# Attention with a row-maximum pass: the score banks of that pass regrouped, in a Trainium2 kernel

## What was changed

The ring of the attention phase has two banks in place of three. Since uses alternate between the heads, each head now has one bank of its own, and a coarse score of a head waits until the one before of the same head was read. The turn no longer takes its place in the ring: it has a bank of its own, `turned`. On VectorE, the wait for the last maximum but one (`max_read, count - 2`) stays only for the first and the last block of a batch. The projection phase keeps a ring of three under another name. The places in MAX_SLOTS are unchanged.

```diff
-RING = 3
+EARLY_RING, RING = 3, 2
...
             ring = ctx.enter_context(nc.psum_tensor("p2_ring", [P, RING, CH], F32))
+            turned = ctx.enter_context(nc.psum_tensor("p2_turned", [2 * QB, P], F32))
...
                 for b, (first, blocks) in enumerate(BATCHES):
-                    if b == LAST:
-                        uses.append(("turn", tile + 1))
                     if taking(tile, b):
                         uses += [("max", tile, b, i, h) for i in range(blocks - 1) for h in (1, 0)]
-            uses.append(("turn", TILES + 1))
...
                 def bank_free(*use):
 
-                    if place[use] < RING:
-                        return
-                    kind, tile, *which = uses[place[use] - RING]
-                    if kind == "turn":
-                        wait(pe, r_copied, min(tile + 1, TILES))
-                        wait(pe, den_read, tile - 1)
-                    else:
-                        wait(pe, max_read, taken(tile, *which))
+                    if place[use] >= RING:
+                        _, *which = uses[place[use] - RING]
+                        wait(pe, max_read, taken(*which))
...
                     wait(pe, den_ready, tile - 1)
-                    bank_free("turn", tile)
-                    nc.tensor.matmul(ring_bank("turn", tile)[0:2 * QB, 0:P], parts[:, :], neg_ident[:, :],
+
+                    wait(pe, r_copied, min(tile, TILES))
+                    wait(pe, den_read, tile - 2)
+                    nc.tensor.matmul(turned[:, :], parts[:, :], neg_ident[:, :],
                                      start=True, stop=True).then_inc(r_turned, 1)
...
                             wait(dve, max_ready, count)
+                            late = i == BATCHES[b][1] - 1
                             if first + i == 0:
                                 wait(dve, max_turned, tile + later)
-                            else:
+                            elif late or i == 0:
+
                                 wait(dve, max_read, count - 2)
-                            late = i == BATCHES[b][1] - 1
                             scored = late_bank(b, h) if late else ring_bank("max", tile, b, i, h)
                             maximum_of(first + i, h, scored).then_inc(max_read, 1)
...
-                                            ring_bank("turn", tile)[0:QB, 0:P].rearrange("b (g n) -> b n g", n=32),
+                                            turned[0:QB, :].rearrange("b (g n) -> b n g", n=32),
...
-                                            ring_bank("turn", tile + 2)[QB:2 * QB, 0:P].rearrange("b (g n) -> b n g", n=32),
+                                            turned[QB:2 * QB, :].rearrange("b (g n) -> b n g", n=32),
```

More of the change, by code:

```diff
@@ L283, in projections_and_attention @@
             aa_ps = ctx.enter_context(nc.psum_tensor("p1_aa", [P, CH], F32))
-            early_ring = ctx.enter_context(nc.psum_tensor("p1_early_ring", [P, RING, CH], F32))
+            early_ring = ctx.enter_context(nc.psum_tensor("p1_early_ring", [P, EARLY_RING, CH], F32))
             gn_ps = early_ring[:, 0, 0:2 * CT].rearrange("p (m s) -> p m s", s=2)
@@ L523, in take @@
                         kind, *which = early_uses[index]
-                        bank = early_ring[:, index % RING, :]
+                        bank = early_ring[:, index % EARLY_RING, :]
                         if kind == "first":
@@ L652, in give @@
                         kind, *which = early_uses[index]
-                        if index >= RING:
-                            before, *of = early_uses[index - RING]
+                        if index >= EARLY_RING:
+                            before, *of = early_uses[index - EARLY_RING]
                             if before == "first":
-                                pe.wait_ge(first_read, index - RING + 1)
+                                pe.wait_ge(first_read, index - EARLY_RING + 1)
                             elif before == "next":
```

## The program it belongs to

```python
q, k, v = (to_tokens(_conv1x1(fmap, w, gain_in)) for w in (wq, wk, wv))   # (8, 4096, 64)
AA = jnp.sum(q * q, axis=-1)
qk = jnp.einsum('bid,bjd->bij', q, k)
sim = -(AA[:, :, None] + AA[:, None, :] - 2.0 * qk) * scale               # 8 x 4096 x 4096
attn = jax.nn.softmax(sim, axis=-1)
out = jnp.einsum('bij,bjd->bid', attn, v)
# x = x + conv1x1(out, wo);  x = x + einsum('bchw,cd->bdhw', group_norm(x), template)
```

## Baseline

| | before |
|---|---|
| time, median of 3 | 2655.11 us (2655.06 to 2656.1) |
| profiled execution: its own time | 2656.28 us |
| its span (first to last instruction) | 2654.4 us |
| TensorE matmul (PE) busy | 2564.0 us, 97% |
| VectorE (DVE) busy | 1872.5 us, 71% |
| ScalarE (ACT) busy | 1312.5 us, 49% |
| GpSimd (POOL) busy | 1924.1 us, 72% |
| granted TensorE clock, mean | 0.988 |

### One profiled run, no edit

The page is one execution under the profiler, slowest core; times in us unless marked ns, Lnnn a source line. Parts: engine busy times, 40 slices in busy tenths (PEclk is TensorE's granted clock), DMA queues, the critical chain, the costliest instruction groups (busy, mean ns, idle before and its releaser), DMA issues. The chain is left out here.

```text
span 2654.4 us, 45760 instructions
## 1 busy us (share of the span) xinstructions
PE 2564.0 (97%) x16296; PEld 1689.2 (64%) x16296; DVE 1872.5 (71%) x2687; ACT 1312.5 (49%) x2427; POOL 1924.1 (72%) x1097
## 2 busy tenths in 40 slices
PE   4999989999999999999999999999999999999597
PEld 3888756666666666666666666666666666665385
DVE  5356457877877777777777777777777777870367
ACT  2344445555555555555555555555555555555213
POOL 1022358888877898888888988898888898888204
PEclk9999989999999999999999999999999999999798
DMA  5374655555566655555776555556765555555543
GB/s 189 92 224 165 231 138 107 119 116 116 115 141 168 152 120 113 117 121 117 148 172 155 118 118 117 112 123 145 170 151 117 116 123 117 116 112 108 172 143 127
DMA packets 192059, 361.10 MB, mean 136 GB/s; under 512 B 50402, under 2 KB 71584, under 8 KB 191840
## 3 DMA queue, kind: packets, MB, share of 16 engines
q0 software_dynamic: 55296, 201.35, 37.2%
q1 hardware_dynamic: 136544, 156.90, 18.2%
HBM read 97.48 MB, written 59.24 MB: 59 GB/s over the span
## 5 line engine op out<-in xcount | busy, mean ns | idle before, releaser
L215 DVE SCALAR_TENSOR_TENSOR p_run_max<-p_ring,p_aa_col,p_run_max 128x512 f32<-128x512 f32 x1720 | 1146.8, 743 | 341.8 <-PE p_ring L827 341.8
L935 ACT ACTIVATE p_probs_a<-p_scores 128x512 f32<-128x512 f32 x1536 | 826.4, 598 | 718.7 <-PE p_scores L880 688.3
L880 PE MATMUL p_scores<-p_q_hl,p_k_hl 64*128 64x512 f32 x6144 | 1157.4, 394 | 6.5 <-PEq L257 6.5
L1072 POOL TENSOR_TENSOR p_den_pool<-p_den_pool,p_probs_a 128x1024 f32<-128x1024 f32 x384 | 981.9, 2557 | 23.2
L880 PEld LDWEIGHTS p_scores<-p_q_hl,p_k_hl 64*128 64x128 f32 x6144 | 844.5, 185 | 145.4 <-issue 64.4
L880 PE MATMUL p_scores<-p_q_ext,p_k_ext 64*128 64x512 f32 x2048 | 700.4, 389 | 0.0
L890 PE MATMUL p_out<-p_probs_a,p_v 128*64 128x512 f32 x3072 | 685.8, 595 | 0.0
L827 PE MATMUL p_ring<-p_q_max,p_k_max 64*128 64x512 f32 x1780 | 677.5, 405 | 0.0
L1072 POOL TENSOR_TENSOR p_den_pool<-p_den_pool,p_probs_b 128x1024 f32<-128x1024 f32 x192 | 496.6, 2587 | 9.4
L890 PEld LDWEIGHTS p_out<-p_probs_a,p_v 128*64 128x64 f32 x3072 | 212.1, 137 | 413.3 <-issue 394.7
L1081 POOL DMA_DIRECT2D p_den_dma<-p_probs_a x288 | 252.5, 877 | 223.8 <-ACT p_probs_a L935 79.2
(11 more groups left out here) (129 smaller groups left out, 2038.0 us busy)
## 6 DMA issues: line engine op xcount, KB each, us to landing
p_den_dma<-p_probs_a POOLq DMA_DIRECT2D x320, 512.0 KB, 4.4
p_den_dma<-p_probs_b POOLq DMA_DIRECT2D x64, 512.0 KB, 4.6
q_scratch<-p_qk_st SPq DMA_DIRECT2D x32, 512.0 KB, 2.7
k_scratch<-p_qk_st SPq DMA_DIRECT2D x32, 512.0 KB, 3.0
p_k_hl<-k_scratch SPq DMA_DIRECT2D x32, 512.0 KB
p_q_hl<-q_scratch SPq DMA_DIRECT2D x32, 512.0 KB, 5.0
p_half<-x_in SPq DMA_DIRECT2D x8, 1024.0 KB, 11.4
v_scratch<-p_v_st SPq DMA_DIRECT2D x32, 256.0 KB, 2.2
```

The lines of the kernel that those rows point to most:

```text
L215: return nc.vector.scalar_tensor_tensor(out=run_max[:, h, :], in0=scored, scalar=own, in1=run_max[:, h, :], op0=ALU.add, op1=ALU.max)
L880: last = nc.tensor.matmul(scores[:, jt % 2, h, :], weight, moving, start=(term == 0), stop=(term == 3))
L935: nc.scalar.activation(prob(jt)[:, h, :], scores[:, jt % 2, h, :], ACT.Exp, scale=0.25).then_inc(probs_ready, 1)
L1072: nc.gpsimd.tensor_tensor(den_pool[:, slot, :, :], before, prob(jt), ALU.add).then_inc(pool_added, 1)
```

## Measured

The kernel now needs 3.7% more time.

| | before | after |
|---|---|---|
| time, median | 2655.61 us (2655.06 to 2656.68) | 2756.19 us (2753.78 to 2756.64) |
| ratio after / before | | 1.0372, 95% interval 1.0359 to 1.0385 |
| span | 2654.4 us | 2754.7 us |
| granted TensorE clock, mean | 0.988 | 0.99 |

The changed kernel is slower by 100.6 us, 3.7%. Both were timed side by side for this table.

What follows compares the result with a forecast made beforehand. TensorE was taken to bound the attention phase. Stalls of 2.0 us less 0.6 replaced were put at 1.2 to 1.5 us for each of 92 stages, 110 to 135 us more: 2770 us, range 2690 to 2820, slower at 0.85.

Steps and rivals of the forecast that it cites:

- Bound: Attention phase: TensorE is busy 97% of the span, and a new wait in its queue is paid in full unless replacing another.
- Round trip of a bank: Score stage, one bank per head: 0.54 us load to VectorE's start, 0.74 maximum, 0.11 to next load, about 1.40 us.
- the first five pairs: Coarse scores at a stage's start: their slots leave 1.14 us per pair, against 1.36 us for the next four.
- Fewer waits on VectorE buy little: VectorE has idle time between the score stages, so removing waits on it gains little by itself.
- the strongest way to the other side: Removed wait sets VectorE's 0.66 us pitch; without it VectorE keeps up, stalls go, about 2635 us; chance of faster 0.09.
- The separate bank for the turn saves nothing: The turn's own bank gains no time, since the bank it used before was free in time.
- Size of the new stalls: TensorE in a 55-step score stage: about 2.0 us of stalls, followed maximum by maximum, on 12.5 us without stalls.
- what they replace: The stage before takes 13.1 us, so already holds some 0.6 us of waits, which the new stalls replace.

## Afterwards

### Why the prediction was right, and where a step missed

**The main cause.** The changed kernel is 100.6 us slower (2756.19 against 2655.61) because TensorE now has to wait at each coarse score until VectorE has read the head's one before, in place of the score three uses back. The kernel before, with its three banks and all else kept and only this wait set two places back, took 2756.68 us: the whole loss. With VectorE's maxima cut to half their width in both kernels, the difference is 12.5 us, so 88 us of the loss are gone. One score stage of 55 steps went from 13.09 to 14.30 us, and 100.6 us over the 92 stages with maxima are 1.09 us each (about 1.2 in the 62 stages of 55 steps, 0.97 in the 30 of 50).

**Bound, right.** The prediction said that TensorE bounds the phase and that a new wait in its queue is paid in full. The score stages together grew by 100.2 us, from 1217.6 to 1317.8, and the span by 100.3. The idle time ahead of the ring's weight loads grew by more, from 38.5 to 192.0 us: a weight load has some slack ahead of its matmul, and a wait within it need not hold the matmul (rows below).

**Round trip of a bank, right.** It was put at 1.40 us: 0.54 from weight load to VectorE's start, 0.74 for the maximum, 0.11 back to the next load. After the change two maxima (one of each head) come every 2 x 0.693 = 1.39 us, and 1.32 us before, when VectorE ran without gaps. Where a head's scores stand 5 steps (1.14 us) apart, or 4 at the very end, the round trip doesn't fit, and there the stage lost 0.65 us at its start and 0.39 at its end. One reading of the places was off: the prediction gave 1.14 us to the first five pairs, but by `MAX_SLOTS` only four pairs of scores (three spacings of each head) stand so.

**Fewer waits on VectorE buy little, right.** With the removed waits put back the kernel took 2756.31 us, and its VectorE rhythm was unchanged (nineteen maxima in 13.21 us, 13.22 without the waits). So the strongest way to the other side, that these waits set the 0.66 us from one maximum to the next, didn't exist: without the waits no two of the ring's maxima start less than 0.666 us apart, and with them put back the least is 0.666 us too. The Trainium skill says of VectorE, in "VectorE: DVE Perf Modes", section "The DRAIN you can't avoid", that a chain of copies takes as long with a semaphore after each as with one after the last. The trace agrees, here for waits on VectorE's own earlier instructions, with 13.21 and 13.22 us.

**The separate bank for the turn saves nothing, right.** The weight loads of 27 turns waited 15.6 us in the traces of both.

**Size of the new stalls, wrong, and what they replace, wrong.** The prediction took 2.0 us of stalls in a stage, of which 0.6 us were there already and would be replaced. Neither holds, and the errors partly cancel. The 0.6 us of the stage before were not waits for the ring: with half-width maxima and three banks the stage still took 13.05 us of its 13.09. They stay beside the new ones; the waits of score loads for ScalarE's exponentials, for one, are 11.5 us after where they were 13.7. And the new stalls are 1.21 us in this stage, not 2.0. The prediction gives only the sum; counted again with its terms on the real places, it is about 0.9 us for the first 15 steps, 0.7 for steps 15 to 45 and 0.5 for the rest (2.1 in all). Measured, these parts took 0.65, 0.17 and 0.39 us more than before. The largest miss is the middle, where a head's scores stand 6 steps (1.36 us) apart. A round trip of 1.40 us against 1.36 loses only some hundredths for each pair. What the count charges beyond that, for a maximum that has to follow the other head's, does not show in the time, and the likely reason is an overlap that the count left out. A coarse score there, before and then after, weight load and matmul:

```profile
1309.15 0.18 PEld L827 LDWEIGHTS p_ring<-p_q_max,p_k_max 64*128 64x128 f32 x1
1309.38 0.39 PE L827 MATMUL p_ring<-p_q_max,p_k_max 64*128 64x512 f32 x1
```

```profile
1332.97 0.18 PEld L825 LDWEIGHTS p_ring<-p_q_max,p_k_max 64*128 64x128 f32 x1
...
1333.13 0.39 PE L825 MATMUL p_ring<-p_q_max,p_k_max 64*128 64x512 f32 x1
```

The load starts 0.23 us ahead of its matmul before and still 0.16 ahead after: it came later by 0.07 us, and the matmul shows no wait of its own. Where the stage does lose, load and matmul start together (1330.24 and 1330.24). No run changed this head start alone, so its share stays an argument.

The 1.2 to 1.5 us net, and so 2770 us, came out close to 1.09 and 2756 us by that cancelling, which is luck: 2.0 us with nothing replaced would have been 184 us over 92 stages, about 2840 us, and 1.21 us less the 0.6 some 56 us, about 2710.

**What stands behind it in the chip.** What holds TensorE is the semaphore's count, not the number of banks as such: three banks with the shorter distance cost as much as two. The Trainium skill says in "PSUM — Partial Sum Buffer", section "PSUM bank collisions raise a hardware error", that PSUM doesn't arbitrate or stall when two engines meet in a bank, and that a program guards it by semaphores, by bank in the simple version. No run here was made to let two engines meet in a bank; that the semaphore wait alone makes the time is what the run with three banks and the shorter wait shows, at 2756.68 us.

**What stays open.** How the 1.21 us of a stage would fall with other places of the coarse scores was not tried; nor what the remaining 12.5 us of two banks with half-width maxima are made of, though its trace has 8.1 us of waits for the maximum of a tile's first block, which kept its width, and the stages with that maximum are 0.29 us longer, 8.7 us over 30. Whether the head start of the weight loads is all that spared the middle of a stage was not tried either.

### What to carry to other kernels

Count a buffer between two engines in time and not in pieces: load, hand-over, reading and release must fit between two uses of the same buffer, here 1.40 us against spacings from 0.91 us (4 steps) to 1.36 (6). A buffer whose consumer lags behind for a stage and catches up in the next needs the depth of that lag; the third bank here was worth 100 us, while the waits that its loss made superfluous were worth nothing. A busy share of 97% before and after told nothing: the idle time ahead of the weight loads, and who ended it, did, though it overstates the cost by the slack of the loads.

### What the runs showed of the hardware that was not expected

A maximum over 256 columns took 483 ns and one over 512 took 743: 0.26 us for the second half, and so, as an estimate from these two, some 0.22 us that don't shrink with the width. A record of a maximum starts every 0.66 us while each lasts 0.74, so records of neighbours overlap by 0.08 us. And VectorE's sum of denominators, which the change doesn't touch, went from 2674 to 3481 ns on the mean of 32; in neither trace does an engine wait for it, and the cause was not looked for.

```profile
L1003 DVE TENSOR_TENSOR p_den_sum<-p_den_dma,p_den_pool 128x1024 f32<-128x1024 f32 x32 | 85.6, 2674 | 53.0 <-DMA p_den_dma<-p_probs_b 53.0
```

```profile
L999 DVE TENSOR_TENSOR p_den_sum<-p_den_dma,p_den_pool 128x1024 f32<-128x1024 f32 x32 | 111.4, 3481 | 47.6 <-DMA p_den_dma<-p_probs_b 47.6
```

The first row is of the kernel before, the second of the one after, both from the page's groups.
